# Four transformer sublayers in one launch: the first two pairs' weights in six pieces, two token queues, and the value weights' low parts on another engine

## The chip, the cores and the metric

The kernel runs on the 8 cores of one Trainium2 chip, in one launch. Two cores share one batch element: both compute the first two sublayers for all of its 256 tokens, and each computes the last two for its own 128 tokens. The cores exchange nothing. The metric is the device time in microseconds of the slowest core; it is compared as the median of several runs.

On each core five engines run their own instruction streams and wait for one another by semaphores: TensorE (PE; PEld is its weight load), VectorE (DVE), ScalarE (ACT), GpSimd (POOL), and SyncE (SP), which here only issues transfers. Each engine works strictly in the order in which its instructions are written, so one that waits holds back all behind it.

## What is computed

The reference is a chain of four sublayers with residuals, each behind a layer norm, on x of 4 x 256 x 256 in fp32:

```
x = x + attention0(layernorm(x))    # 16 heads of 128: q, k, v = x W^T; softmax(mask(q k) / sqrt(128)) v; W_O
x = x + ffn0(layernorm(x))          # fp8-rounded weights, silu(gate) * up, down
x = x + attention1(layernorm(x))    # one head of 256 with a tanh-gated bias
x = x + ffn1(layernorm(x))          # Hadamard transforms around silu(gate) * up, down
```

The change is wholly in the first sublayer. For each head the scores are masked to the lower triangle, divided by sqrt(128), passed through softmax, applied to v, and the 16 heads' results are multiplied by W_O and summed.

## The kernel before

**Tiles and pairs.** The 256 tokens are two tiles of 128 rows. The 16 heads are worked in 8 pairs (p = 0 to 7); the three projections of a pair are called which = 0, 1, 2 for q, k, v, and n = 3p + which numbers them. Matrix products of full fp32 accuracy are made as three products of parts: each operand is split into a high part (a rounded copy, type fp32r, made by ScalarE with `copy`, line 742) and a low part (the operand minus its high part). The weights' low parts are made by GpSimd in `w_lo` (line 1293, its subtraction is line 1291), the tokens' and the projections' low parts by VectorE (`lo`, line 987).

**Loads.** SP issues every load, in the order of lines 347 to 375. The weights of q, k and v of a pair lie side by side (768 KB). Pair 0 comes in three pieces, one for each of q, k, v, with a semaphore each (`loaded_first`); pairs 1 and later come whole into three slots. `mask_f`, `vecs`, the output weights `wo` (256 KB a pair), a half of the fp8 weights (`q8_raw`), `rows` and `had` follow. From p = 3 on each load waits until GpSimd has made the low parts of the pair that had the slot, and each `wo` load until `o_lo` has freed its slot.

**The first pair.** TensorE runs 14 warming products, turns the tokens (`turn_tokens`), and projects pair 0 (`proj_tile`, products at line 384). Then come the scores of both heads (`scores`, line 452 starts each), the projections of pair 1, the turning of the first head's softmax (`turn`, line 463), the value projection, and `attend`. ScalarE's order is: the three high parts of pair 0, the tokens' high parts (`ln_hi`), the first high part of pair 1, and then in turn a projection's high part (`proj_part`) and one of pair 1's. VectorE's order is the layer norm, the tokens' low parts, three small operations on `vecs` (`cam`, `su_neg`, `wscale`, lines 1119 to 1123), and then proj_part, `maxima` (mask, scale and row maximum, line 1054) and `sums` (the reciprocal of the row sums, `rinv`, line 1062). proj_part(p, 1) makes `k_lo` and last `k_first`, on which the scores of the pair wait. GpSimd's order is the six low parts of pairs 0 and 1, `o_lo(0)`, the normalisation of both heads (`normalise`, line 1311, two instructions a head), and the first two low parts of pair 2.

**The loop** over p = 1 to 6 repeats this with the next pair's projections between, and the rest of the program follows it.

## Time and profile before

| | us |
|---|---|
| runs | 151.12, 138.59, 138.47 |
| median | 138.59 |
| the profiled execution | 137.92 |
| its slowest core's span (core 4) | 136.1 |
| spans of the eight cores | 133.6 to 136.1 |
| busy on core 4: PE, DVE, ACT, POOL | 125.6, 91.2, 88.9, 80.8 |

The span is the time from a core's first instruction to its last; the profiled execution's own time is longer by what lies around the span. All rows of the trace count their times from the start of the core's span, and each row is of core 4 unless its group says otherwise. An engine's busy time says how much it worked, not whether the end waited for it; that is read from the chain of waits and from the idle times ahead of single instructions.

### The profile page before, as it was taken

What the parts mean: (1) busy time and instruction counts of PE and PEld (TensorE: products, weight loads), DVE (VectorE), ACT (ScalarE), POOL (GpSimd) and SP (SyncE); (2) the same over time, 40 slices, a digit from 0 to 9 for tenths busy, and PEclk for the clock granted to TensorE, in tenths of its full rate; (3) what the DMA queues carried; (4) which work ended last, traced back from release to release, by engine and by line L of the source; (5) the groups of instructions that cost most, each with busy time, mean ns of one, the idle gap of its engine ahead of it and who ended that gap; (6) DMA issues with size and microseconds to landing.
All of it is one profiled execution on the core that took longest, in us unless ns stands there. A gap on an engine that the chain in (4) does not pass through costs nothing.

```text
span 136.1 us, 2617 instructions; the slowest of 8 cores (133.6 to 136.1 us)
## 1 busy us (share of the span) xinstructions
PE 125.6 (92%) x878; PEld 109.4 (80%) x878; DVE 91.2 (67%) x297; ACT 88.9 (65%) x242; POOL 80.8 (59%) x89
## 2 busy tenths in 40 slices
PE   5939499999999999999999989989999999899992
PEld 2429499989999999999999968739977976538990
DVE  2722565787778969789787585665749569595741
ACT  3152765899898898888967476575574433788540
POOL 0082972769898778496689983039960796007300
PEclk9999869999999999999999999999999999999999
DMA  3899999950799999950200000000000000000001
GB/s 101 171 269 323 353 284 368 335 194 8 246 284 270 323 306 342 336 217 5 77 2 2 0 0 5 0 0 0 0 5 0 0 0 0 0 0 0 7 0 39
DMA packets 4477, 16.57 MB, mean 122 GB/s; under 512 B 624, under 2 KB 1392, under 8 KB 3824
## 3 DMA queue, kind: packets, MB, share of 16 engines
q1 hardware_dynamic: 4464, 16.41, 38.4%
q8 instruction: 7, 0.11, 0.3%
q14 instruction: 6, 0.05, 0.1%
HBM read 16.28 MB, written 0.13 MB: 121 GB/s over the span
## 4 chain that ended last, share of the span: by engine, by line
PE 73%; DVE 8%; DMA 6%; ACT 4%; POOL 3%; SPq 2%; issue 2%; POOLq 0%; DVEq 0%
PE bank_pj L384 23%; PE bank_o L384 13%; DMA qkv_raw<-in_qkv 6%; PE bank_s L384 6%; PE bank_t L463 4%; PE bank_z L384 4%; PE bank_s L452 3%; PE bank_pj L585 3%; PE bank_pj L714 3%; PE bank_m L384 2%; POOL wqkv_lo L1291 2%; PE bank_z L479 2%; PE bank_z L714 2%; PE bank_m L714 1%; PE bank_pj L664 1%
## 5 line engine op out<-in xcount | busy, mean ns | idle before, releaser
L1291 POOL TENSOR_TENSOR wqkv_lo<-qkv_raw,wqkv_hi 128x512 fp32r<-128x512 f32 x24 | 30.4, 1289 | 16.7 <-ACT wqkv_hi L742 16.7
L384 PE MATMUL bank_pj<-xt_hi,wqkv_hi 128*128 128x256 f32 x64 | 19.0, 304 | 2.3 <-ACT xt_hi L742 2.3
L742 ACT ACTIVATE wqkv_hi<-qkv_raw 128x512 fp32r<-128x512 f32 x24 | 14.4, 624 | 6.6 <-DMA qkv_raw<-in_qkv 6.6
L796 ACT ACTIVATE prob<-prob,nbias 128x128 f32<-128x128 f32 (+1 forms) x32 | 14.2, 447 | 5.8 <-DVE nbias L1054 5.8
L384 PE MATMUL bank_pj<-xt_hi,wqkv_lo 128*128 128x256 f32 x64 | 17.9, 287 | 0.0
L384 PE MATMUL bank_pj<-xt_lo,wqkv_hi 128*128 128x256 f32 x64 | 17.9, 287 | 0.0
L1311 POOL TENSOR_SCALAR probn<-prob,rinv 128x128 f32<-128x128 f32 (+1 forms) x30 | 12.5, 428 | 6.8 <-DVE rinv L1062 6.6
L384 PEld LDWEIGHTS bank_pj<-xt_hi,wqkv_hi 128*128 128x128 f32 x64 | 12.4, 197 | 2.5 <-ACT wqkv_hi L742 2.5
L1054 DVE CUSTOM_DVE_ANT_0 prob<-bank_s,mask_f 128x128 f32<-128x128 f32 (+1 forms) x32 | 10.1, 356 | 6.2 <-PE bank_s L384 6.2
L384 PEld LDWEIGHTS bank_pj<-xt_lo,wqkv_hi 128*128 128x128 f32 x64 | 12.4, 196 | 0.0
L384 PEld LDWEIGHTS bank_pj<-xt_hi,wqkv_lo 128*128 128x128 f32 x64 | 12.2, 194 | 0.0
L1291 POOL TENSOR_TENSOR wo_lo<-wo_raw,wo_hi 128x512 fp32r<-128x512 f32 x8 | 10.3, 1292 | 0.0
L987 DVE TENSOR_TENSOR k_lo<-bank_pj,k_hi 128x512 fp32r<-128x512 f32 (+1 forms) x10 | 6.4, 637 | 5.1 <-ACT k_hi L742 5.0
L1291 POOL TENSOR_TENSOR wqkv_lo<-wd_a,wqkv_hi 128x512 fp32r<-128x512 f32 x3 | 3.8, 1275 | 9.2 <-ACT wqkv_hi L742 9.2
L452 PE MATMUL bank_s<-k_first,q_first 128*128 128x128 f32 x32 | 7.2, 309 | 1.7 <-DVE k_first L1037 1.7
L742 ACT ACTIVATE pt_hi<-bank_t 128x256 fp32r<-128x256 f32 x15 | 5.7, 378 | 4.0 <-PE bank_t L463 4.0
L463 PE MATMUL bank_t<-ident,probn 128*128 128x128 f32 x45 | 7.5, 275 | 0.8 <-DVE probn L1179 0.5
L384 PE MATMUL bank_o<-wo_hi,z_hi 128*128 128x256 f32 x28 | 8.1, 289 | 0.0
L987 DVE TENSOR_TENSOR pt_lo<-bank_t,pt_hi 128x256 fp32r<-128x256 f32 x15 | 6.3, 419 | 2.7 <-ACT pt_late L742 2.6
L384 PE MATMUL bank_pj<-wqkv_hi,xt_hi 128*128 128x256 f32 x28 | 8.0, 285 | 0.0
L384 PE MATMUL bank_o<-wo_hi,z_lo 128*128 128x256 f32 x28 | 7.9, 283 | 0.0
L384 PE MATMUL bank_pj<-wqkv_hi,xt_lo 128*128 128x256 f32 x28 | 7.9, 283 | 0.0
(269 smaller groups left out, 413.4 us busy)
## 6 DMA issues: line engine op xcount, KB each, us to landing
qkv_raw<-in_qkv SPq DMA_DIRECT2D x7, 768.0 KB, 13.6
q_raw<-in_q SPq DMA_DIRECT2D x2, 1152.0 KB, 12.3
wo_raw<-in_wo SPq DMA_DIRECT2D x8, 256.0 KB, 7.6
ug<-in_ug SPq DMA_DIRECT2D x1, 2048.0 KB, 12.0
l1w<-in_l1w SPq DMA_DIRECT2D x1, 1280.0 KB, 12.7
wd_a<-in_wd SPq DMA_DIRECT2D x1, 1024.0 KB, 13.7
qkv_raw<-in_qkv SPq DMA_DIRECT2D x3, 256.0 KB, 5.0
rows<-in_rows SPq DMA_DIRECT2D x1, 512.0 KB, 14.1
```

The source lines that it names most:

```text
L384: mm = nc.tensor.matmul(dst, lhs, rhs, start=start and n == 0, stop=stop and n == len(pairs) - 1)
L452: nc.tensor.matmul(bank[:, 0:P], q_first[:, slot, h, :], k_first[:, slot, h, :], start=True, stop=False)
L463: mm = nc.tensor.transpose(bank_turn(u)[:, n * P:(n + 1) * P], probn[:, u % 2, n * P:(n + 1) * P], ident[:, :])
L479: mm = nc.tensor.matmul(bank[:, z0 + P:z0 + SEQ], v_late[:, p % 2, h, :], pt_late[:, u % 2, :], start=False, stop=h == 1 or last)
L585: mm = nc.tensor.matmul(bank[:, g * SEQ:(g + 1) * SEQ], w[:, k, c, :], x[:, k, :], start=n == 0 and k == 0 and g == 0, stop=n == 1 and k = ...
L714: mm = nc.tensor.matmul(bank[:, g * P:(g + 1) * P], ug[:, k, c, g, :], xs[:, 1 + k, :], start=k == 0 and g == 0, stop=k == KC - 1 and g == 1)
L742: return nc.scalar.activation(dst, src, ACT.Copy, **kw)
L796: a = nc.scalar.activation(prob[:, u % 2, cs], prob[:, u % 2, cs], ACT.Exp, bias=nbias[:, u, qt:qt + 1], scale=-1.0, accum_out=rsum[:, u, ...
L987: return nc.vector.tensor_tensor(dst, src, f32(hi), ALU.subtract)
L1054: a = nc.vector.tensor_tensor_reduce(prob[:, u % 2, cs], bank_s[u % 2][:, cs], mask_f[:, (1 - qt) * P:2 * P], -INV_SQRT_DH, 3e38, ALU.add, ...
L1291: return nc.gpsimd.tensor_tensor(dst, src, f32(hi), ALU.subtract)
L1311: a = nc.gpsimd.tensor_scalar(probn[:, u % 2, cs], prob[:, u % 2, cs], rinv[:, u, qt:qt + 1], 1.0, ALU.mult, ALU.mult)
```

## The change

- **Loads.** SP issues the first token tile, then six pieces: q, k and v of pair 0 and q, k and v of pair 1 (`loaded_second` are the new semaphores). ScalarE issues the second token tile and `ident` as its own first instructions. On SP mask and vecs wait for the second piece to land, pair 2's weights for the fourth, and both first `wo` loads and the first half of q8 for the sixth. `rows` and `had` are issued late, behind the weights of pair 7.
- **Low parts.** w_lo(0, 2) and w_lo(1, 2), the value weights of pairs 0 and 1, move from GpSimd to VectorE (semaphore `wqkv_split_dve`); `weights_split(n)` names the semaphore and count on which a reader of projection n's weights waits.
- **Orders.** ScalarE makes a high part of pair 1 ahead of each projection's high part of pair 0, takes pair 2's high parts and `o_hi(0)` between the parts of pair 1, and `o_hi(1)` ahead of the first fp8 copy. VectorE's operations on vecs stand behind pt_part(0, 0), ahead of proj_part(1, 1), and the last two on `cam` move from ahead of the loop to the end of its step p = 2. GpSimd makes w_lo(2, 0), w_lo(2, 1), o_lo(0) and w_lo(2, 2) behind both normalisations of pair 0.
- **Warming.** 13 products in place of 14 at the start, and two behind the turning of the tokens. The table load of ScalarE reads `ones_b` in place of `ident`.

```diff
...
 C1 = I1 // P
-WARMING = 14
-WARM_LN2, WARM_LN3, WARM_LN4 = 1, 1, 2
+WARMING = 13
+WARM_LN1, WARM_LN2, WARM_LN3, WARM_LN4 = 2, 1, 1, 2
...
-            return loaded_qkv[p % QKV_SLOTS], 16 * (p // QKV_SLOTS + (p % QKV_SLOTS != 0))
+            return loaded_qkv[p % QKV_SLOTS], 16 * (p // QKV_SLOTS + (p % QKV_SLOTS == 2))
+        def weights_split(n):
+            if n in (2, 5):
+                return wqkv_split_dve, n // 3 + 1
+            return wqkv_split, n + 1 - (n > 2) - (n > 5)
...
         def _(sp):
-            for t in range(NT):
-                sp.dma_start(xres[:, t, :], x_v[:, t, :]).then_inc(loaded_x[t], 16)
-            sp.dma_start(ident[:, :], mats_in[:, M_ID:M_ID + P]).then_inc(loaded_ident, 16)
-            for n in range(3):
-                sp.dma_start(qkv_raw[:, 0, n, :], qkv_in[0, :, n * W_PART:(n + 1) * W_PART])\
-                    .then_inc(loaded_first[n], 16)
+            sp.dma_start(xres[:, 0, :], x_v[:, 0, :]).then_inc(loaded_x[0], 16)
+            for p in range(2):
+                for n in range(3):
+                    sp.dma_start(qkv_raw[:, p, n, :], qkv_in[p, :, n * W_PART:(n + 1) * W_PART])\
+                        .then_inc((loaded_first, loaded_second)[p][n], 16)
+            sp.wait_ge(loaded_first[1], 16)
             sp.dma_start(mask_f[:, :], mats_in[:, M_MASK:M_MASK + 2 * P]).then_inc(loaded_mask, 16)
             sp.dma_start(vecs[:, :], vecs_in).then_inc(loaded_vecs, 16)
-            for p in (1, 2):
-                sp.dma_start(qkv_raw[:, p, :, :], qkv_in[p]).then_inc(loaded_qkv[p], 16)
-                sp.dma_start(wo_raw[:, p - 1, :], wo_in[p - 1]).then_inc(loaded_wo[p - 1], 16)
+            sp.wait_ge(loaded_second[0], 16)
+            sp.dma_start(qkv_raw[:, 2, :, :], qkv_in[2]).then_inc(loaded_qkv[2], 16)
+            sp.wait_ge(loaded_second[2], 16)
+            for p in range(WO_SLOTS):
+                sp.dma_start(wo_raw[:, p, :], wo_in[p]).then_inc(loaded_wo[p], 16)
             half = PAIRS // 2
             sp.dma_start(q8_raw[:, 0:half, :], q8_in[:, 0:half, :]).then_inc(loaded_q8[0], 16)
-            sp.dma_start(rows[:, :, :], rows_in).then_inc(loaded_rows, 16)
-            sp.dma_start(had[:, :], mats_in[:, M_H:M_H + P]).then_inc(loaded_had, 16)
             later = [(q8_raw[:, half:, :], q8_in[:, half:, :], loaded_q8[1]), (ug[:, :, :, :, :], ug_in, loaded_ug),
-                     (wd_a[:, :, :], wd_in, loaded_wd), (l1w[:, :, :, :], l1w_in, loaded_l1w)]
+                     (wd_a[:, :, :], wd_in, loaded_wd), (l1w[:, :, :, :], l1w_in, loaded_l1w),
+                     (rows[:, :, :], rows_in, loaded_rows)]
             for p in range(3, PAIRS):
-                sp.wait_ge(wqkv_split, 3 * (p - QKV_SLOTS) + 3)
+                sp.wait_ge(*weights_split(3 * (p - QKV_SLOTS) + 2))
+                if p == QKV_SLOTS:
+                    sp.wait_ge(*weights_split(1))
                 sp.dma_start(qkv_raw[:, p % QKV_SLOTS, :, :], qkv_in[p]).then_inc(loaded_qkv[p % QKV_SLOTS], 16)
...
                     sp.dma_start(dst, src).then_inc(done, 16)
+            sp.dma_start(had[:, :], mats_in[:, M_H:M_H + P]).then_inc(loaded_had, 16)
             p = PAIRS - 1
...
                 n = 3 * p + which
-                pe.wait_ge(*((wqkv_split, n + 1) if n else (wqkv_hi_done, 1)))
+                pe.wait_ge(*(weights_split(n) if n else (wqkv_hi_done, 1)))
                 before = [m for m in range(n) if bank_proj(m) is bank_proj(n)]
...
             turn_tokens(0)
+            keep_warm(bank_o, WARM_LN1)
             for which in range(3):
...
-                nc.scalar.activation(table[:, :], ident[:, 0:1], func)
+                nc.scalar.activation(table[:, :], ones_b[:, 0:1], func)
...
                     return
-                if p == 0:
-                    act.wait_ge(loaded_first[which], 16)
+                if p < 2:
+                    act.wait_ge((loaded_first, loaded_second)[p][which], 16)
                 else:
...
-            act.wait_ge(loaded_ident, 16)
+            act.dma_start(xres[:, 1, :], x_v[:, 1, :]).then_inc(loaded_x[1], 16)
+            act.dma_start(ident[:, :], mats_in[:, M_ID:M_ID + P]).then_inc(loaded_ident, 16)
+            act.wait_ge(ones_ready, 1)
             load_table(ACT.Exp)
...
             ln_hi(0)
-            w_hi(1, 0)
             for which in range(3):
+                w_hi(1, which)
                 proj_part(0, which)
-                if which < 2:
-                    w_hi(1, which + 1)
+            exps(0, 0)
+            exps(0, 1)
+            w_hi(2, 0)
+            proj_part(1, 0)
+            w_hi(2, 1)
+            pt_part(0, 0)
+            proj_part(1, 1)
+            o_hi(0)
+            w_hi(2, 2)
+            pt_part(0, 1)
+            proj_part(1, 2)
             act.wait_ge(cam_arg, 1)
             nc.scalar.activation(cam[:, 1:2], cam[:, 0:1], ACT.Exp, scale=-1.0).then_inc(cam_exp, 1)
-            o_hi(0)
-            exps(0, 0)
-            exps(0, 1)
-            proj_part(1, 0)
-            pt_part(0, 0)
-            proj_part(1, 1)
-            w_hi(2, 0)
-            pt_part(0, 1)
-            proj_part(1, 2)
-            w_hi(2, 1)
             for p in range(1, PAIRS - 1):
...
                 if p == 1:
+                    o_hi(1)
                     fp8_magnitude()
...
                     fp8_magnitude()
-                w_hi(*((p + 2, 0) if p >= 2 else (2, 2)))
+                w_hi(p + 2, 0)
                 proj_part(p + 1, 1)
-                if p == 1:
-                    o_hi(1)
-                    w_hi(3, 0)
                 w_hi(p + 2, 1)
...
             ln_lo(0)
-            v.wait_ge(loaded_vecs, 16)
-            nc.vector.scalar_tensor_tensor(out=cam[:, 0:1], in0=vec(V_W1), scalar=0.5, in1=vec(V_W0),
-                                           op0=ALU.mult, op1=ALU.add).then_inc(cam_arg, 1)
-            nc.vector.tensor_scalar(su_neg[:, :], vec(V_SU + 1), -1.0, None, ALU.mult)
-            nc.vector.tensor_scalar(wscale[:, :], vec(V_WUP, 2 * C1), 1.0 / 16, None, ALU.mult).then_inc(cam_done, 1)
+            def w_lo(p):
+                v.wait_ge(wqkv_hi_done, 3 * p + 3)
+                lo(wqkv_lo[:, p, 2, :, :], two(qkv_raw[:, p, 2, :]), wqkv_hi[:, p, 2, :, :]).then_inc(wqkv_split_dve, 1)
+            w_lo(0)
             proj_part(0, 0)
...
             proj_part(0, 2)
+            w_lo(1)
             sums(0, 1)
...
             pt_part(0, 0)
+            v.wait_ge(loaded_vecs, 16)
+            nc.vector.scalar_tensor_tensor(out=cam[:, 0:1], in0=vec(V_W1), scalar=0.5, in1=vec(V_W0),
+                                           op0=ALU.mult, op1=ALU.add).then_inc(cam_arg, 1)
+            nc.vector.tensor_scalar(su_neg[:, :], vec(V_SU + 1), -1.0, None, ALU.mult)
+            nc.vector.tensor_scalar(wscale[:, :], vec(V_WUP, 2 * C1), 1.0 / 16, None, ALU.mult).then_inc(cam_done, 1)
             proj_part(1, 1)
             pt_part(0, 1)
-            v.wait_ge(cam_exp, 1)
-            step(nc.vector.tensor_scalar(cam[:, 2:3], cam[:, 1:2], 1.0, None, ALU.add))
-            nc.vector.reciprocal(cam[:, 3:4], cam[:, 2:3]).then_inc(cam_done, 1)
             for p in range(1, PAIRS - 1):
...
                         fp8_next()
+                if p == 2:
+                    v.wait_ge(cam_exp, 1)
+                    step(nc.vector.tensor_scalar(cam[:, 2:3], cam[:, 1:2], 1.0, None, ALU.add))
+                    nc.vector.reciprocal(cam[:, 3:4], cam[:, 2:3]).then_inc(cam_done, 1)
             p = PAIRS - 1
...
             for p in range(2):
-                for which in range(3):
+                for which in range(2):
                     w_lo(p, which)
-            o_lo(0)
             normalise(0, 0)
...
             w_lo(2, 1)
+            o_lo(0)
+            w_lo(2, 2)
             for p in range(1, PAIRS):
...
                 normalise(p, 1)
-                if p <= 2:
-                    w_lo(p + 1, 2)
                 if p in (1, PAIRS - 1):
                     o_lo(p)
-                for which in range(2 if p == 1 else 3):
+                for which in range(3):
                     w_lo(p + 2, which)
```

## Rows read from the trace of the kernel before

**Rows 1.** Spans of the cores.
```profile
core 0: 134.5 us, clock 0.999
...
core 4: 136.1 us, clock 0.985
```

**Rows 2.** Chain that ended last: shares by engine, then pieces (start, us, what).
```profile
PE 73%; DVE 8%; DMA 6%; ACT 4%; POOL 3%; SPq 2%; issue 2%; POOLq 0%; DVEq 0%
...
4.48 8.32 DMA qkv_raw<-in_qkv
...
14.25 0.49 ACT k_hi L742
...
28.47 1.43 PE bank_pj L384 x12
```

**Rows 3.** Timeline: start, us, engine, line, operation, count [idle before <-releaser].
```profile
8.50 0.63 ACT L742 ACTIVATE wqkv_hi<-qkv_raw 128x512 fp32r<-128x512 f32 x1 [0.29 <-DMA qkv_raw<-in_qkv]
...
9.55 0.71 PE L384 MATMUL bank_pj<-xt_hi,wqkv_hi 128*128 128x256 f32 x4 [2.34 <-ACT xt_hi L742]
...
15.84 0.65 PE L452 MATMUL bank_s<-k_first,q_first 128*128 128x128 f32 x2 [1.73 <-DVE k_first L1037]
...
24.19 0.49 PE L452 MATMUL bank_s<-k_first,q_first 128*128 128x128 f32 x2
```

**Rows 4.** Timeline of core 0's TensorE: first scores of pairs 0 and 1.
```profile
15.45 0.49 PE L452 MATMUL bank_s<-k_first,q_first 128*128 128x128 f32 x2 [1.56 <-DVE k_first L1037]
...
22.61 0.39 PE L452 MATMUL bank_s<-k_first,q_first 128*128 128x128 f32 x2
```

**Rows 5.** Stretch with PEclk third from last; then core 7's timeline.
```profile
15.00:20.00 5.00, 4.16 (x22) 4.16 (x23) 2.96 (x14) 3.07 (x12) 4.25 (x5) 0.66 0.99 313
...
15.62 0.49 PE L452 MATMUL bank_s<-k_first,q_first 128*128 128x128 f32 x2 [2.10 <-DVE k_first L1037]
```

**Rows 6.** Stretches; the last columns are PEclk, DMA share, GB/s.
```profile
3.00:4.50 1.50, 1.50 (x5) 0.54 (x4) 1.34 (x7) 0.20 (x1) 0.00 (x0) 1.00 0.68 105
4.50:8.00 3.50, 2.71 (x12) 1.22 (x10) 1.64 (x9) 1.05 (x2) 0.83 (x1) 1.00 0.98 224
8.00:13.00 5.00, 3.45 (x29) 3.48 (x30) 1.64 (x5) 1.57 (x5) 2.92 (x3) 1.00 0.97 303
```

**Rows 7.** Timeline of SP's issues: pair 0's three pieces, pair 2's weights.
```profile
2.11 1.38 SPq L351 DMA_DIRECT2D qkv_raw<-in_qkv  x3
...
5.43 0.62 SPq L356 DMA_DIRECT2D qkv_raw<-in_qkv  x1
```

**Rows 8.** Timeline: z_lo of pair 0, and the product that needs it.
```profile
28.75 0.68 DVE L987 TENSOR_TENSOR z_lo<-bank_z,z_hi 128x512 fp32r<-128x512 f32 x1
...
29.73 0.28 PE L384 MATMUL bank_o<-wo_hi,z_hi 128*128 128x256 f32 x1
```

**Rows 9.** Timelines of cores 0 and 7; then core 4, one tile, min/median/max ns.
```profile
8.16 3.77 POOL L1291 TENSOR_TENSOR wqkv_lo<-qkv_raw,wqkv_hi 128x512 fp32r<-128x512 f32 x3 [7.71 <-DVE normed L1026]
...
9.75 0.96 DVE L1119 SCALAR_TENSOR_TENSOR cam<-vecs 128x1 f32<-128x1 f32 x1
...
10.69 1.27 DVE L1123 TENSOR_SCALAR wscale<-vecs 128x16 f32<-128x16 f32 x1
...
10.35 0.16 DVE L1123 TENSOR_SCALAR wscale<-vecs 128x16 f32<-128x16 f32 x1
...
L987 DVE TENSOR_TENSOR wo_lo<-qkv_raw,wo_hi x6: 274/280/936, 125.8 to 131.3; 128x128 fp32r<-128x128 f32 x6
```

**Rows 10.** Timelines of core 0's VectorE, GpSimd and ScalarE behind its first scores.
```profile
18.55 0.41 DVE L1040 COPY v_late<-bank_z 128x256 f32<-128x256 f32 x1
...
18.42 1.71 POOL L1311 TENSOR_SCALAR probn<-prob,rinv 128x128 f32<-128x128 f32 x4 [0.27 <-DVE rinv L1062]
...
18.91 0.36 ACT L742 ACTIVATE q_hi<-bank_pj 128x256 fp32r<-128x256 f32 x1
...
20.39 0.27 ACT L742 ACTIVATE pt_late<-bank_t 128x128 f32<-128x128 f32 x1
```

**Rows 11.** The page's DMA issues: count, KB each, median us to landing.
```profile
qkv_raw<-in_qkv SPq DMA_DIRECT2D x7, 768.0 KB, 13.6
```

More of the change, by code:

```diff
@@ L241, in build_program @@
         loaded_first = [sem(f"loaded_first{n}") for n in range(3)]
+        loaded_second = [sem(f"loaded_second{n}") for n in range(3)]
         loaded_qkv = [sem(f"loaded_qkv{n}") for n in range(QKV_SLOTS)]
@@ L260, in build_program @@
         wqkv_split = sem("wqkv_split")
+        wqkv_split_dve = sem("wqkv_split_dve")
         wo_hi_done = sem("wo_hi_done")
```

## The prediction

> **What bounds the kernel now.** I read the spans of the cores first, then the chain of waits, then the timeline of each engine up to 32 us. The slowest core, core 4, spans 136.1 us and core 0 spans 134.5 [rows 1]; the profiled execution took 137.92 us, so 1.8 us lie around the span, and the median of the runs is 138.59, 0.67 above it. All sums below are made against core 4's span and then set against that median.
>
> The chain of waits has one long DMA step, the second pair's weights, issued at 4.48 and 8.32 us under way; that is the whole 6% that the page gives to DMA on the chain, so no later load sets the end. Behind it ScalarE makes the high parts, and only then k_hi of the first pair, at 14.25 [rows 2]. The first scores product starts at 15.84; call that moment S0. The projections that feed it began at 9.55, and those waited 2.34 us for xt_hi, which stands in ScalarE's order behind the third piece of the first weights, high part at 8.50 [rows 3]. So the start is set twice by landings of weights. The scores of the second pair (S1) start at 24.19 on core 4 and at 22.61 on core 0: 8.35 and 7.16 us behind S0 [rows 3, 4]. Core 4 spent part of that at the lower clock [rows 5]. From S1 to the end both cores take 111.9 us (136.1 - 24.19 and 134.5 - 22.61). TensorE is the bound there: in the loop twelve products take 1.43 us, 0.12 each [rows 2]. The change edits almost nothing behind S1, so the question is when S1 starts.
>
> **Weights in pieces, gated.** With a piece per part, ScalarE takes w_hi(1, 0) when that piece lands, and no longer holds q_hi and k_hi back for all 768 KB. If nothing waits for the second pair, k_hi comes when the second projection ends: 9.55, 23 steps of 0.12, the last product's 0.28 and 0.04, so 12.63; from k_hi to the first scores are 1.59 us [rows 2, 3], hence S0 = 14.22 against 15.84, a gain of 1.62 us even where the first weights land no earlier. The middle piece must be there by about 12.1. The first 768 KB moved at 224 GB/s [rows 6], so the next 512 KB behind 8.48 take 2.3 us and land at 10.8: cover 1.3 us, and nothing is charged.
>
> **One token tile per queue.** Two issues (one x and ident) leave SP's queue ahead of the first weights; three issues take 1.38 us, so the first weights' issue moves up from 2.11 by 0.92 us at most [rows 7]. Against this, from 3.0 to 4.5 us only 105 GB/s moved although the requests were out [rows 6]; if that lull ends at a fixed time, the gain is nothing. I take 0.5, between the ends, as no row tells them apart. The Trainium skill, DMA: Bandwidth & Descriptors (section Issuing engines are not separate DMA queues), says that DMAs of all issuing engines run on the same DMA engines and interleave, and that issuing from several saves only issue time; as the bytes ahead of the third piece stay the same, by it the term would be near 0 and the sum 138.9, and no row of before has two queues to show it. The two issues cost ScalarE 0.46 us each, as on SP, ahead of its first copy, hidden by its wait for the first piece.
>
> **WARM_LN1, one warming less.** Some 0.4 us fewer ahead and 0.8 more in the idle 2.34 us of [rows 3]: nothing, as TensorE waits there anyway. It lessens the idle time ahead of the projections.
>
> **Value weights' low parts on VectorE.** Two low parts of 128x512 cost VectorE about 0.65 us each (z_lo, of that size, takes 0.68 [rows 8]) and leave GpSimd (1.26 each, 3.77 for three [rows 9]). The first falls into VectorE's wait for q_hi and costs nothing. The second, w_lo(1), stands ahead of sums(0, 1), and here a row decides. Three operations with small operands in SBUF show it: on core 0, while GpSimd ran three w_lo back to back from 8.16 (boundaries near 9.4, 10.7 and 11.9), cam took 0.96 us and wscale 1.27, each until one of GpSimd's operations ended; on core 7 wscale took 0.16 with GpSimd done; and a 128x128 low part with both inputs in SBUF took 0.94 where its like take 0.28 [rows 9]. So such an operation of VectorE waits out GpSimd's current instruction, and GpSimd's next one starts at the same boundary. The Trainium skill, SBUF — State Buffer (section Who interferes with whom), calls this an exclusive lock that whichever engine issues first holds for the whole instruction; the trace agrees that it is held (1.27 against 0.16), but if VectorE were the first at the second boundary the loss worked out below would be 0.7 and the sum 137.1, while on core 0 GpSimd was the first.
>
> The change moves just these three (cam, su_neg, wscale) from a place where VectorE waited anyway to one between pt_part(0, 0) and proj_part(1, 1), that is ahead of k_first, on which S1 waits. On core 0's times (S0 at 15.45) [rows 4, 10]: v_late ends 18.96; w_lo(1) waits for the second half of the first normalise (a pair is 0.86 of the 1.71 us, so 19.28) and ends at 19.93. rinv of the second head comes then, and its normalise runs 20.17 to 21.02. GpSimd's next is w_lo(2, 0), whose high part ScalarE has made ahead of q_hi: 21.0 to 22.27, then w_lo(2, 1) to 23.55. ScalarE takes w_hi(2, 0) (0.52) ahead of q_hi and w_hi(2, 1) ahead of pt_hi, so pt_late starts at 20.49 in place of 20.39 and pt_lo runs 20.80 to 21.22. So cam arrives at 21.15, 0.15 behind the start of w_lo(2, 0): it waits until 22.27, and wscale until 23.55. k_lo and k_first (0.6 and 0.4) then end near 24.5, and S1 starts at 24.57 against 22.61: **1.96 us lost**. TensorE idles 1.9 us there.
>
> **The clock.** Core 4 idled 1.73 us ahead of S0 and then fell to 0.5 of full speed (mean 0.66 over 15 to 20 us), core 7 idled 2.10 and did not fall [rows 3, 5]. On core 4 the fall cost 8.35 - 7.16 = 1.19 us. The idle time ahead of S0 goes (scores start 0.4 us behind the projections), a gain of 1.19; the new one of 1.9 us is of the same length, and eight cores can draw it. I charge 0.9, bounds 0 and 1.19.
>
> **Order of o_hi, o_lo.** o_hi(1) now stands ahead of the fp8 copy and z_part(0): z_lo, 28.75 to 29.43, is 0.52 later, past 29.73 where TensorE needs it [rows 8]: 0.3 us, bounds 0 and 0.35. o_lo(0) and w_lo(2, 2) ahead of normalise(1, 0) end before it is due, if S1 is late as above; rows and had are loaded later but read past 80 us; the third and later pairs gain 576 KB of queue ahead of them. wo of the third pair, and the fifth pair's weights behind it, now wait on SP for o_lo(0), which comes some 4 us later; as no load behind 4.48 is on the chain [rows 2], I put this at nothing, and were that cover gone it would show as rival 3 does, one for one. The last two operations on cam move from ahead of the loop into a step where VectorE is not the bound, as the chain shows (8%) [rows 2]. All these at nothing.
>
> **Sum.** -1.62 - 0.5 + 1.96 - 1.19 + 0.9 + 0.3 = -0.15 us: 138.59 becomes **138.4 us**, no change. Chance 0.55. Its own range, with the bounds of the terms, is 137.0 to 139.4.
>
> **Rivals.**
> 1. cam comes before w_lo(2, 0). The margin is 0.15 us on times that I know to 0.2. Then wscale alone waits for one operation, S1 loses 0.75 us and TensorE idles under 1 us, so no clock is charged: -1.62 - 0.5 + 0.75 - 1.19 + 0.3 = -2.3: 136.3. For it the small margin, against it that ScalarE's two copies delay pt_lo. 0.17.
> 2. None of the three waits, as GpSimd starts w_lo(2, 0) over 0.2 us later than I work out. S1 is bound by TensorE as on core 0 now; o_lo(0) and w_lo(2, 2) then hold normalise(1, 0) some 0.4 us: -1.62 - 0.5 - 1.19 + 0.3 + 0.4 = -2.6: 136.0, and 135.5 with the whole 0.92. 0.17.
> 3. **Slower:** the third pair's weights come late. They are issued when the second pair's first piece lands, near 9.2, in place of 5.43 [rows 7]. ScalarE asks for them ahead of q_hi of the second pair, at S0 + 3.5 = 17.2, and every microsecond past that is on the path. A 768 KB load took 13.6 us at the median [rows 11]: landing 22.8, 5.6 us late, in place of the 1.96 and of the clock's 0.9: 141.1, and over 2% slower with another 0.3 us. Against it: only 664 KB lie ahead of it, some 2.5 us at 303 GB/s [rows 6], so that it would land near 15. 0.06.
> 4. The change doesn't bring S0 forward, as the middle piece comes only past 13.6. 512 KB would have to take 5.1 us, at the 105 GB/s of the early lull; rows at 224 and 303 GB/s speak against it. Then 1.96 + 0.3 are lost with nothing gained: 140.9. 0.05.
>
> **Range and chances.** 135.6 to 139.4 holds cases 1 and 2 but for their ends, and the likeliest; left out are rivals 3 and 4 and the fastest part of 2, under 2 in 10. A change under 2% (135.8 to 141.4) can't be told from none here. Faster takes half of rivals 1 and 2, which lie around 135.8 once the first weights' term may be 0.92: 0.17. Slower takes most of rival 3 and a little of 4: 0.05. The rest, 0.78, is the same.
>
> **What would show it.** S0 near 13.7 to 14.2 on core 4's like; first high part of the second pair near 9.5; wscale over 1 us and S1 some 9 us behind S0, with TensorE idle ahead of it for k_first; a granted clock of 0.5 behind S1 on some cores. Were wscale 0.16 us long and S1 7.2 us behind S0, the likeliest case falls and rival 2 stands. A ScalarE wait for qkv_raw over 1 us at w_hi(2, 0) would be rival 3.

## The result and the profile after

149.23 us (median of 4 runs, 149.09 to 149.6) against 138.53 for the kernel before: ratio 1.0796 [1.0733, 1.0859], so slower by 8%, where 138.4 and "no change" was forecast. The profiled execution took 149.09 us. The time of a run is that of its slowest core; some runs hold a pair of cores at a low clock and others don't, so below the ends of cores are compared at like clock, and where runs are counted, all are.

The spans of the cores come first, and they are the finding (compare [rows 1]):

```profile
core 0: 147.1 us, clock 0.829
core 1: 147.0 us, clock 0.830
core 2: 137.6 us, clock 0.988
core 3: 135.6 us, clock 0.997
core 4: 147.2 us, clock 0.830
core 5: 147.3 us, clock 0.830
core 6: 134.9 us, clock 0.998
core 7: 135.0 us, clock 1.000
```

Two pairs of cores, (0, 1) and (4, 5), are 9.4 to 12.4 us longer than the four others, and their mean clock is 0.83. The four others end at 134.9 to 137.6 us, the cores of the kernel before at 133.6 to 136.1. In the other three runs the low cores are 0 to 3; 2 and 3; 2 to 5: whole pairs each time. The page of the slowest core shows that the low clock is no passing dip:

```profile
span 147.3 us, 2622 instructions; the slowest of 8 cores (134.9 to 147.3 us)
...
PE   6959998999999999999999999989999999899992
...
PEclk9999888888888888888888888888888888888888
```

PEclk is 9 in the first four slices only. The stretches below are of core 0, then of core 3; the third column from the end is the granted clock:

```profile
core 0 of [0, 1, 2, 3, 4, 5, 6, 7], span 147.1 us
...
10.00:13.50 3.50, 3.50 (x31) 3.49 (x30) 1.71 (x4) 2.02 (x4) 2.83 (x2) 1.00 0.85 143
14.00:18.00 4.00, 4.00 (x30) 4.00 (x31) 2.38 (x12) 2.31 (x10) 0.83 (x2) 0.81 1.03 330
...
36.00:48.00 12.00, 12.00 (x92) 12.00 (x92) 10.05 (x31) 9.37 (x30) 7.85 (x11) 0.81 0.98 328
60.00:130.00 70.00, 68.85 (x402) 58.64 (x402) 44.27 (x144) 39.62 (x105) 38.49 (x39) 0.81 0.04 10
...
core 3 of [0, 1, 2, 3, 4, 5, 6, 7], span 135.6 us
...
36.00:48.00 12.00, 12.00 (x102) 11.78 (x101) 10.43 (x32) 10.23 (x30) 7.99 (x12) 1.00 0.99 295
```

Between 13.5 and 14 us, as the projections of the first pair give way to its scores, the clock of cores 0, 1, 4 and 5 goes from 1.00 to 0.81 (0.8125 in the records) and stays there. The level is neither the full 2.4 GHz nor the half of [rows 5]. With TensorE busy through 36 to 48 us on both cores, core 0 gets 92 products done and core 3 102.

The steps that the prediction was made of can be read on core 3, at full clock (TensorE, then VectorE, then GpSimd; start, us):

```profile
14.33 0.49 PE L464 MATMUL bank_s<-k_first,q_first 128*128 128x128 f32 x2 [0.31 <-DVE k_first L1049]
...
19.61 0.36 PE L396 MATMUL bank_pj<-wqkv_hi,xt_hi 128*128 128x256 f32 x1 [0.66 <-DVE q_first L1046]
...
23.16 0.49 PE L464 MATMUL bank_s<-k_first,q_first 128*128 128x128 f32 x2 [0.97 <-DVE k_first L1049]
...
19.99 0.94 DVE L1148 SCALAR_TENSOR_TENSOR cam<-vecs 128x1 f32<-128x1 f32 x1
...
20.92 1.26 DVE L1152 TENSOR_SCALAR wscale<-vecs 128x16 f32<-128x16 f32 x1
22.10 0.68 DVE L999 TENSOR_TENSOR k_lo<-bank_pj,k_hi 128x512 fp32r<-128x512 f32 x1
...
19.62 2.53 POOL L1310 TENSOR_TENSOR wqkv_lo<-qkv_raw,wqkv_hi 128x512 fp32r<-128x512 f32 x2
```

S0 is at 14.33 with 0.31 us of idle ahead of it, where [rows 3, 4] have 1.73 and 1.56. cam and wscale each last until one of GpSimd's two low parts ends, and S1 follows 8.83 us behind S0, against 7.16.

### The profile page after: what moved, and what is told of

Same layout as the page of the kernel before. It is cut to its first block, busy times and chain, and to the rows that moved or that the text cites. A ratio compares the mean times of both kernels' runs of the same rounds, so it can differ in the third digit from the quotient of the medians.

```text
span 147.3 us, 2622 instructions; the slowest of 8 cores (134.9 to 147.3 us)
## 1 busy us (share of the span) xinstructions
PE 139.1 (94%) x879; PEld 122.4 (83%) x879; DVE 93.1 (63%) x299; ACT 89.4 (61%) x242; POOL 78.4 (53%) x87
## 4 chain that ended last, share of the span: by engine, by line
PE 87%; DMA 4%; DVE 3%; ACT 2%; issue 1%; SPq 1%; DVEq 0%
PE bank_pj L396 27%; PE bank_o L396 14%; PE bank_s L396 6%; PE bank_z L396 4%; DMA qkv_raw<-in_qkv 4%; PE bank_t L475 4%; PE bank_s L464 3%; PE bank_pj L598 3%; PE bank_pj L727 3%; PE bank_z L491 2%; PE bank_m L396 2%; PE bank_pj L529 2%; PE bank_z L727 2%; PE bank_m L727 1%; PE bank_pj L677 1%; PE bank_z L529 1%
## 5 line engine op out<-in xcount | busy, mean ns | idle before, releaser
L1310 POOL TENSOR_TENSOR wqkv_lo<-qkv_raw,wqkv_hi 128x512 fp32r<-128x512 f32 x22 | 28.2, 1304 | 12.1 <-DVE normed L1038 6.1
L1330 POOL TENSOR_SCALAR probn<-prob,rinv 128x128 f32<-128x128 f32 (+1 forms) x30 | 12.4, 425 | 17.8 <-DVE rinv L1074 17.7
L396 PE MATMUL bank_pj<-xt_hi,wqkv_hi 128*128 128x256 f32 x64 | 20.0, 320 | 1.8 <-ACT xt_hi L755 1.8
L809 ACT ACTIVATE prob<-prob,nbias 128x128 f32<-128x128 f32 (+1 forms) x32 | 14.2, 445 | 8.5 <-DVE nbias L1066 8.5
L396 PE MATMUL bank_pj<-xt_lo,wqkv_hi 128*128 128x256 f32 x64 | 18.8, 302 | 0.0
L396 PE MATMUL bank_pj<-xt_hi,wqkv_lo 128*128 128x256 f32 x64 | 18.8, 301 | 0.0
L396 PEld LDWEIGHTS bank_pj<-xt_hi,wqkv_hi 128*128 128x128 f32 x64 | 13.7, 217 | 2.3 <-ACT wqkv_hi L755 2.3
L396 PEld LDWEIGHTS bank_pj<-xt_lo,wqkv_hi 128*128 128x128 f32 x64 | 13.7, 217 | 0.0
L396 PEld LDWEIGHTS bank_pj<-xt_hi,wqkv_lo 128*128 128x128 f32 x64 | 13.6, 216 | 0.0
L475 PE MATMUL bank_t<-ident,probn 128*128 128x128 f32 x45 | 8.6, 306 | 0.0
L396 PE MATMUL bank_o<-wo_lo,z_hi 128*128 128x256 f32 x28 | 8.5, 304 | 0.0
L396 PE MATMUL bank_pj<-wqkv_lo,xt_hi 128*128 128x256 f32 x28 | 8.5, 304 | 0.0
## 6 DMA issues: line engine op xcount, KB each, us to landing
l1w<-in_l1w SPq DMA_DIRECT2D x1, 1280.0 KB, 10.4
```

The lines of the kernel that those rows point to most:

```text
L396: mm = nc.tensor.matmul(dst, lhs, rhs, start=start and n == 0, stop=stop and n == len(pairs) - 1)
L475: mm = nc.tensor.transpose(bank_turn(u)[:, n * P:(n + 1) * P], probn[:, u % 2, n * P:(n + 1) * P], ident[:, :])
L809: a = nc.scalar.activation(prob[:, u % 2, cs], prob[:, u % 2, cs], ACT.Exp, bias=nbias[:, u, qt:qt + 1], scale=-1.0, accum_out=rsum[:, u, ...
L1310: return nc.gpsimd.tensor_tensor(dst, src, f32(hi), ALU.subtract)
L1330: a = nc.gpsimd.tensor_scalar(probn[:, u % 2, cs], prob[:, u % 2, cs], rinv[:, u, qt:qt + 1], 1.0, ALU.mult, ALU.mult)
```

## The experiments

Most of these runs went to one chip, here B; the last three groups to others, C, D and E. On which chip the result was taken isn't recorded. "Early" is a stretch at 0.8125 that begins at 13 to 21.5 us, "late" one that begins behind that. A pair is two cores (0 and 1, 2 and 3, ...); the records show their falls within 0.3 us of each other on each core's own time. A run without a trace has only mean clocks; there a pair counts as at the level where both are under 0.98 (one stretch at 0.5 alone leaves 0.985 or more). That misses a pair which is at the level for less than some 14 us (0.02 x 135 / 0.1875).

**Is it the idle ahead of the first scores? Filled in the kernel before.**

```
 for which in range(3):
     proj_tile(0, which)
+for i in range(12):
+    nc.tensor.matmul(bank_o[:, 0:SEQ], xt_hi[:, i % KC, 0:P], xt_hi[:, i % KC, :], start=True, stop=True)
```

> The kernel before with one thing added: 12 products of the split tokens with themselves (128x256, results never read) on TensorE between the projections of pair 0 and the first scores, so that the 1.56 to 2.1 us of idle there [rows 3, 4] are filled with about 1.4 us of work. Nothing of the change is in it. Theory A (the lasting clock of 0.8125 comes to a pair of cores when TensorE on both goes from the projections into the scores without that idle): it shows here too, on the pairs of which no core is at half clock then, and those cores end 11 to 13 us later, at 146 to 148 us. Theory B (it comes from what else the change moves: loads, VectorE, GpSimd, ScalarE): no more often than in the kernel before, 137 to 139.5 us; a core whose clock is at 0.5 then pays 1.4 us for the products.

Measured: 1.0013 [0.9976, 1.005], but the level was on 20 of 20 pairs of cores 0 to 3 in ten runs, against 16 of 78 in the 39 runs of the kernel before on this chip; in the trace all four pairs fell early. One run stayed low, at 148.5 us with cores 0 to 3 at 0.84 to 0.85. Theory A was right on the fall and wrong on the time: the early falls of the trace last 6 to 15 us, not to the end.

**The same with ones.** `keep_warm(bank_o, 7)` in the same place.

> The kernel before with its idle ahead of the first scores filled again, now by 7 products of ones with ones (128x512, 0.21 us each), the products that it warms the clock with, in place of 12 of token data. If TensorE's unbroken work as such brings the clock to 0.8125 (theory A), cores 0 to 3 show the level as with token data, in nearly every run against one in five of the kernel before, the first fall at 17 to 21 us. If it is what the products switch (rival F: operands that are all alike draw little), the level on cores 0 to 3 stays as rare as in the kernel before. The time is 139 to 140.5 us either way.

Measured: 139.62 us (138.97 before); the level on 4 of 12 pairs of cores 0 to 3. Here is the stretch behind the first scores, of core 0 filled with token data:

```profile
18.00:24.00 6.00, 6.00 (x46) 5.85 (x46) 4.16 (x15) 3.70 (x12) 3.42 (x6) 0.81 1.02 345
```

And of core 1 filled with ones:

```profile
18.00:24.00 6.00, 5.88 (x50) 5.67 (x50) 4.31 (x15) 4.20 (x15) 3.44 (x7) 1.00 0.99 342
```

TensorE is about as busy in both, the clock is not the same. So the kind of products counts, not that TensorE is occupied, as rival F had it. That their values decide isn't shown by this pair alone: the ones are bf16 and the token data fp32r, and no run filled the idle with changing bf16 data. The Trainium skill, TensorE: Matmul & The Clock Gate (section Seeing it yourself), tells of a peak-current limiter that takes a whole die to 13/16 of the clock (1.95 GHz) once three of its cores run dense products, and that operands of all ones don't trip it. The measured 0.8125 is that level, and 4 of 12 against 20 of 20 fits the part on operands. The extent differs: in the result cores 0 and 1 are at 0.83 and cores 2 and 3 of their die (cores 0 to 3) at 0.988 and 0.997, and in 13 runs of the kernel before on chip D, with all eight cores at work, no core's mean clock is under 0.97.

**The kernel before, for its trace.**

> The kernel before itself, to have its trace beside those of its variants: on this chip the granted clock of cores 0 to 3 shows 0.8125 in about one in five runs of it, of cores 4 to 7 in four of five. If an unbroken stretch of TensorE work into the first scores brings the first fall (theory A), the stretches at 0.8125 here begin behind 35 us, as in the changed kernel with the pause (39 to 42 us), and none begins at 17 to 21 us. If the fall has nothing to do with that idle, some begin at 17 to 21 us here too. The ratio is 1 within 1%.

Measured: 138.04 us; no pair fell early, one for 3.5 us at 57 us. As expected of theory A.

**The pause put back into the changed kernel.** ScalarE copies three times into a bank nobody reads, TensorE waits for it:

```
+pe.wait_ge(paused, 3)                      # ahead of scores(0, 0)
+for i in range(3):                         # ScalarE, behind proj_part(0, 2)
+    if i:
+        act.wait_ge(paused, i)
+    copy(bank_o[:, :], ones_b[:, :]).then_inc(paused, 1)
```

> The changed kernel with one thing added: TensorE waits ahead of the first scores for three copies of 128x512 on ScalarE (into a bank nobody reads), some 2 us of idle in the place where the kernel before has 1.56 to 2.1 us [rows 3, 4]. Theory A (without this idle the clock of a pair of cores falls to 0.8125): on cores 0 to 3 the level is as rare as in the kernel before, S0 is at 15.8 to 16.3 us, cores at full clock end 2 us later than in the changed kernel, at 136.6 to 137.6 us. Theory B (it comes from the loads or from the other engines' new order): as many pairs have the level as in the changed kernel, and the time is 2 us above that.

Measured: 142.87 us, 1.0323 [1.0251, 1.0395]. The first scores on core 2's timeline:

```profile
15.68 0.49 PE L465 MATMUL bank_s<-k_first,q_first 128*128 128x128 f32 x2 [2.23 <-ACT bank_o L757]
```

And stretches of the same core, with its clock at 1.00 behind the scores and 0.91 in the mean of 36 to 48 us:

```profile
18.00:24.00 6.00, 4.87 (x40) 4.47 (x38) 5.43 (x12) 5.40 (x18) 4.64 (x7) 1.00 0.67 217
36.00:48.00 12.00, 12.00 (x96) 11.78 (x95) 10.53 (x35) 9.66 (x30) 8.68 (x12) 0.91 1.00 327
```

The early fall is gone on all four pairs, but 10 of 12 pairs of cores 0 to 3 still met the level: in the trace at 39 to 42 us on three pairs. And five of eight cores fell to 0.5 behind the pause; cores 2 and 3 did neither and stayed at 1.00 to 42 us. Theory A holds for the early fall only; what brings the late one the pause doesn't tell.

**The warm products.** WARM_LN1 = 0, WARMING = 14.

> The changed kernel without its two new warm products behind the transposes of the first tokens, with 14 instead of 13 at the start as in the kernel before. Theory A (the missing idle ahead of the first scores): nothing changes, 0.8125 on one or two pairs in every run, 148.5 to 150 us. Rival C (the two products start TensorE's dense work so much earlier that the clock falls): 0.8125 is gone, and the time is 137 to 139 us, the cores of the changed kernel that kept full clock having ended at 134.7 to 138 us.

Measured: 1.005 [1.0, 1.01], the level on 14 of 20 pairs of cores 0 to 3: rival C falls.

**The loads alone**, put into the kernel before (the gates and orders of the rest as there):

```
-for t in range(NT):
-    sp.dma_start(xres[:, t, :], ...)       # and ident
+sp.dma_start(xres[:, 0, :], ...)           # tile 1 and ident from ScalarE's queue
...
-    sp.dma_start(qkv_raw[:, 1, :, :], qkv_in[1]).then_inc(loaded_qkv[1], 16)
+for n in range(3):
+    sp.dma_start(qkv_raw[:, 1, n, :], ...).then_inc(loaded_second[n], 16)
```

> The kernel before with the loads alone changed: pair 1's weights in three pieces, the second token tile and the identity issued by ScalarE, and ScalarE splitting each piece as it lands; every engine's order of work, VectorE's, GpSimd's and the gates of the later loads as before. By the first two terms of the prediction (-1.62 and -0.5 us) S0 is at 13.9 to 14.4 us and S0 to S1 stays at 7.1 to 7.2 us, so cores at full clock end 1.2 to 2.1 us before those of the kernel before, at 132.6 to 133.4 us. Rival (mask, vectors and pair 2's weights crowd the pieces): S0 at 15 us or later. Theory A of the clock (the idle ahead of S0 shrinks to 0.3 us) has 0.8125 on cores 0 to 3 in most runs, time 137 to 138.5 us; theory B (the other engines' new order brings it) has it in one run of five there.

Measured: 137.63 us against 138.97, early falls on three of four pairs, the level on 7 of 10 pairs of cores 0 to 3; one run at 145.35. Its gain and its falls are both there without any of the new orders.

**Where S0 to S1 goes: cam, su_neg, wscale.** The three, and ScalarE's exponential of cam, behind sums(1, 1) and z_part(0).

> The changed kernel with cam, su_neg and wscale on VectorE (and ScalarE's exponential of cam) moved from ahead of the k parts of pair 1 to behind the softmax sums of pair 1, so past S1. Theory of the prediction (they wait there for GpSimd's low parts of pair 2's weights and put S1 off by 1.7 us with the value weights' low part): S0 to S1 falls from 8.83 us to 7.2 to 7.9 us, and the cores at full clock end 0.9 to 1.6 us earlier unless the three meet GpSimd at their new place, where each can cost up to 1.27 us [rows 9]. Rival (S1 goes by ScalarE or GpSimd, the three are hidden): S0 to S1 stays within 0.2 us of 8.83. On the clock: theory A has 0.8125 as often as in the changed kernel (148 to 150 us); rival D (VectorE's and GpSimd's waits in this stage bring it) has it rarer.

Measured: 0.9915 [0.9863, 0.9966]. S0 to S1 fell to 8.03 us, with the clock at 0.8125 from 18.5 us on every core. VectorE's k_first ends 6.8 us behind S0 there (20.85 - 14.03 on core 1), in the changed kernel 8.8 (23.11 - 14.33 on core 3), and TensorE no longer waits for it ahead of S1.

**And pair 1's value weights back on GpSimd.**

> The kernel of the experiment on cam, su_neg and wscale (there S0 to S1 was 8.04 us at full clock, of 8.86 with the three in place), and pair 1's value weights' low part back on GpSimd, ahead of the first normalise, where GpSimd stands idle for 3.5 us in the changed kernel. Theory of the prediction (that low part on VectorE waits for GpSimd too and is the rest of the delay): S0 to S1 falls to 7.2 us as in the kernel before, and cores at full clock end at 132.8 to 133.4 us, 2 us ahead of the changed kernel's. Rival (GpSimd's own work, now longer by 1.5 us, holds normalise back): S0 to S1 stays at 8 us or grows.

Measured: 0.9942 [0.9901, 0.9983]. S0 to S1 is about 7.69 us on the two cores at full clock and 8.03 on those at the level: the same as in the run before it, whose 8.04 the expectation wrongly calls full clock. Core 1, at full clock, on TensorE's timeline:

```profile
13.50 0.49 PE L464 MATMUL bank_s<-k_first,q_first 128*128 128x128 f32 x2 [0.31 <-DVE k_first L1049]
...
21.20 0.39 PE L464 MATMUL bank_s<-k_first,q_first 128*128 128x128 f32 x2
```

VectorE's q_lo starts 4.37 us behind S0 with w_lo(1) ahead of it and without (18.40 - 14.03 on core 1 of the run before, 17.87 - 13.50 here). So w_lo(1) on VectorE costs nothing, and the three small operations are the whole of 8.83 - 7.69 = 1.14 us. The last 0.53 down to 7.16 stands in its trace (ScalarE, then TensorE, core 1):

```profile
16.96 0.61 ACT L755 ACTIVATE wqkv_hi<-qkv_raw 128x512 fp32r<-128x512 f32 x1
17.48 0.36 ACT L755 ACTIVATE q_hi<-bank_pj 128x256 fp32r<-128x256 f32 x1
...
18.77 0.36 PE L396 MATMUL bank_pj<-wqkv_hi,xt_hi 128*128 128x256 f32 x1 [0.65 <-DVE q_first L1046]
```

ScalarE makes w_hi(2, 0) ahead of q_hi, so q_first comes late and TensorE waits 0.65 us for the bank. No run took this apart; it is read, not shown.

**ScalarE's o_hi(1) back behind the k part of pair 2.**

> The kernel with cam, su_neg and wscale behind the softmax sums of pair 1 and pair 1's value weights' low part on GpSimd, and besides ScalarE's high part of pair 1's output weights back behind the k part of pair 2, where the kernel before has it. The prediction put 0.3 us on its place ahead of z_part(0); S1 to S2 measures 8.23 us at full clock with it there (7.87 in the kernel before). If that term is right, S1 to S2 falls to 7.85 to 7.95 us and cores at full clock end 0.3 us earlier, at 133.4 to 134.2 us; rival (the extra time is GpSimd's new order): S1 to S2 stays at 8.2 us. The level 0.8125 stays as it was; time 137.2 to 138.3 us.

Measured: 138.91 us (138.97 before), one run at 148.25. S1 to S2 is 7.89 us on cores 4 to 7, where the kernel without this edit has 8.32 with the level over the same stretch: 0.43 us for a term of 0.3. The two cores at full clock end at 133.5 and 133.7.

**The changed kernel on chip B.**

> The changed kernel itself, beside its variants on one chip. If the level 0.8125 is the change's own (theory A, no idle ahead of the first scores, or theory B, the other engines' new order), pairs of cores have it more often than in the kernel before on the same chip, and the time is above the kernel before by what the level takes: 140 us where it lasts some 15 us at a time, 149 us where it lasts to the end. If it is the chip's and not the change's (rival E), both kernels have it equally and the ratio is within 1% of 1.

Measured: 139.9 us, 1.0141 [0.9954, 1.0327], the level on 7 of 8 pairs of cores 0 to 3, never to the end.

**On chip C: the changed kernel, the loads alone, the orders alone** (the last is the changed kernel with the loads and warm products of the kernel before).

> The changed kernel again, on the same chip, for an interval. Theory (on cores at full clock its gain ahead of S0 and its loss between S0 and S1 cancel, and what is left is the clock): cores at full clock end at 134.7 to 135.8 us like those of the kernel before, 0.8125 is on nearly every pair of cores 0 to 3, ratio 1.005 to 1.015, and some runs stay at 0.8125 to the end, at 146 to 150 us. Rival: the time of the step with the result (149 us in four runs of four) is the kernel's own, and comes again here in most runs.

> The kernel before with the loads alone changed, as run once already (137.4 to 138.1 us beside 138.4 to 139.5 of the kernel before, one run at 145.35 us with cores 0 to 3 at 0.86): more runs of it, for an interval and for how often the clock stays at 0.8125 to the end. Theory: cores at full clock gain 1.4 us, cores with the new stretches at 0.8125 give 1 us or more of it back; ratio 0.985 to 0.995, and about one run in eight at 144 us or more. Rival: no run of that kind again, the first one was chance.

> The changed kernel with the loads of the kernel before (one transfer for pair 1's weights, both token tiles and the identity on SyncE's queue, no gates, 14 warm products at the start and none behind the transposes): the new orders of VectorE, GpSimd and ScalarE alone. S0 is at 15.5 to 16.5 us with 1.5 to 2.5 us of idle ahead of it, S0 to S1 8.8 to 8.9 us, so cores at full clock end at 136.3 to 137.5 us, 2 us behind the kernel before. On the clock: if the loads bring the fall, by taking the idle away (theory A), no stretch at 0.8125 begins at 17 to 21 us; and those that begin at 39 to 45 us are as rare on cores 0 to 3 as in the kernel before (16 of 78 pairs of cores in its runs). If the new orders bring the late ones, as the changed kernel with the pause has them (10 of 12 pairs), they are in most runs here. Time 138.5 to 141 us.

Measured: 142.22, 141.56 and 144.58 us, and 143.5 before. On this chip cores 0 to 3 are at the level for 51 us and more at a time in the traces of all three (the mean clock of the kernel before there is 0.88 to 0.91), cores 4 to 7 hardly ever. Spans of the changed kernel:

```profile
core 3: 139.5 us, clock 0.914
core 4: 135.5 us, clock 1.000
...
die 0 (median of its cores): 139.7 us, clock 0.911
die 1 (median of its cores): 135.2 us, clock 1.000
```

So here the changed kernel's median is 0.991 of the kernel before. The ratio of the loads alone, 141.56 / 143.5 = 0.987, is as expected; the two other expectations of the time miss, as they took chip B's clock for granted. One run of the orders (178.96 us, clocks down to 0.66) and one of the loads (155.78, down to 0.76) stand far out, and nothing here explains them. The orders alone, of which no early fall was expected, fell early on one pair of cores 0 to 3: the one of which neither core had idled over 0.36 us ahead of S0.

**On chip D: the same three and the pause.**

> The changed kernel once more, because the chip decides much: on one chip 0.8125 came in stretches of 4 to 20 us on all pairs of cores (139.9 us, 139.2 before), on another it lay on cores 0 to 3 in both kernels and on cores 4 to 7 in neither (142.2 us, 143.5 before), in the result it lasted to the end in the changed kernel alone (149.2 us, 138.5 before). Theory (the change itself is worth less than 1 us of either sign, the rest is when and where the chip lowers the clock): cores at full clock end at 134.7 to 135.8 us here too, and the time follows the clock of the slowest pair: 135 us plus 0.10 to 0.11 us for each us at 0.8125. Rival (some other loss of the change): a core at full clock ends later than 136.5 us.

> The kernel before with the loads alone changed, beside the changed kernel on one chip. Theory (the loads take the idle ahead of the first scores away, and that alone brings the early fall): where the changed kernel has 0.8125 from 13 to 21 us on, this one has it too, on as many pairs of cores; its time is 1 to 2 us below the changed kernel's, since S0 to S1 is 7.2 us instead of 8.85. Rival (the new orders bring the fall): here the level is as rare as in the kernel before, 136.5 to 138 us.

> The changed kernel with the loads of the kernel before, beside the two others on one chip. Theory: the idle of 1.5 to 2.5 us ahead of S0 is back on cores at full clock, the early fall rare, and cores at full clock end at 136 to 137.7 us. Rival (the new orders bring the fall): the level is on as many pairs of cores as in the changed kernel.

> The changed kernel with TensorE's wait for three copies of ScalarE ahead of the first scores, beside the others on one chip. Theory: no stretch at 0.8125 begins before 21 us, as in its first run, but from 35 us on they come on the pairs of cores that the chip lowers anyway; cores at full clock end at 137.6 us. Rival: where the changed kernel falls early, this one falls early too, since the order of the other engines brings it.

Measured: before 138.1 us; changed 137.48, 0.9971 [0.9932, 1.001]; loads 147.49 (one run of four at 135.41); orders 139.93, 1.0132 [1.0085, 1.0179]; pause 141.17, 1.0213 [1.0158, 1.0269]. This chip does what the result did: cores 0 and 1 at 0.83 and the run at 147 to 153 us in 2 of 10 runs of the changed kernel, 3 of 4 with the loads alone, 1 of 4 with the pause, in none of 4 with the orders alone and none of 13 of the kernel before. The profiled runs had no fall to 0.8125, but the mean clocks of the low ones date theirs: 0.829 to 0.832 with the changed kernel and the loads alone make the level last from about 13 to 15 us to the end, so those falls are early. The low run with the pause had 0.824 on both cores, which makes it last from about 18 us where one stretch at 0.5 went ahead of it, from 27 where two did. These are estimates from clock and span alone. If the first holds, a fall came early in spite of the idle. The first scores of pairs 0 and 1 on TensorE's timeline, with the loads alone (core 1):

```profile
14.53 0.49 PE L455 MATMUL bank_s<-k_first,q_first 128*128 128x128 f32 x2 [0.31 <-DVE k_first L1042]
...
21.70 0.39 PE L455 MATMUL bank_s<-k_first,q_first 128*128 128x128 f32 x2
```

And with the orders alone (core 2):

```profile
15.72 0.49 PE L462 MATMUL bank_s<-k_first,q_first 128*128 128x128 f32 x2 [2.00 <-DVE k_first L1045]
...
24.57 0.49 PE L462 MATMUL bank_s<-k_first,q_first 128*128 128x128 f32 x2 [0.98 <-DVE k_first L1045]
```

The loads move S0, the orders move S1, each by itself. The cost of the level that the first expectation names, 0.10 to 0.11 us for each us, is too high: core 0 of the result lost 147.1 - 135.3 = 11.8 us in 133 us of it, 0.09.

**A break of ones behind the loads alone**, `keep_warm(bank_o, 5)` ahead of scores(0, 0), on chip E.

> The kernel before with the loads alone changed, and 5 products of ones with ones (128x512, 0.21 us each) on TensorE between the projections of pair 0 and the first scores, where 0.31 us of idle are left: 1.07 us of work that switches little, a net 0.75 us. Theory (the early fall to 0.8125 needs an unbroken stretch of products of changing data, and ones break it as idle does: 4 of 12 pairs of cores 0 to 3 with 1.5 us of ones, 20 of 20 with token data): the level is rarer than with the loads alone (10 of 18 pairs of cores 0 to 3 on two chips, lasting to the end on one pair in 3 of 4 runs of the last), S0 is at 14.6 to 15 us, cores at full clock end at 133.8 to 134.4 us, and the time where no pair falls is 136 to 136.9 us, below both kernels. Rival (1.07 us of ones is too short a break): as many pairs at 0.8125 as with the loads alone, 137.5 to 148.5 us.

Measured: 139.52 us against 140.37. On this chip all pairs of cores 0 to 3 meet the level in both kernels, and with the break all four pairs fell early (18.5 to 20.3 us). On the fall this is as the rival had it: the break kept none away here. The loads alone didn't run on this chip, so what they would do there without the break is open.

**All traces together** (the two runs with products of ones left out, since they broke the stretch with another kind of work). In 21 pairs one core or both idled 1.34 to 2.87 us ahead of S0: none fell early. In 51 pairs neither idled over 1.2 us: 30 fell early. The chips weigh in differently: on B it is 0 of 8 against 23 of 28, on D no trace has a fall with the idle (7 pairs) or without (9).

| cores whose clock was 0.997 or more | how many | median end, us |
|---|---|---|
| before | 162 | 134.5 |
| loads alone | 49 | 133.2 |
| orders alone | 32 | 136.9 |
| changed | 134 | 135.3 |

## Why the prediction was wrong, step by step

- **The clock, the step that failed.** The sum had -1.19 for the fall to 0.5 that goes and +0.9 for one behind the new idle, both passing and both at the level of [rows 5]. In the result two pairs fell to 0.8125 as the first scores began; the level lasted to the end and cost 11.8 us, against a range that ended at 139.4. That much the trace shows, and no rival had it. The idle that the sum struck out as pure gain had kept such falls rare: 0 early falls in 21 traced pairs with it, 30 in 51 without, and 20 of 20 pairs of cores 0 to 3 at the level on chip B when it alone was filled. That its loss set off the lasting falls is argued, not shown: filling it alone was tried on chip B only, where the early falls mostly pass (one run of ten took 148.5 us). In the runs of the result and of chip D taken together, 9 of 18 of kernels without the idle took 147 us or more, and 2 of 25 of kernels with it. One of these two is the row that could have warned: a run of the kernel before took 151.12 us, a time that no step of the sum explains (its clocks aren't on record).
- **The two terms of 0.5.** -1.19 was right in kind: on cores 4 to 7 of chip C, 23 of 44 cores of the kernel before show a half-clock stretch (mean clock 0.985 to 0.988) and 0 of 44 of the changed one, and the slowest of the four ends at 136.3 and 135.5 us at the median. +0.9 was wrong: the new idle is 0.66 and 0.97 us, in two pieces, in place of 1.9 in one, and in the traces of the changed kernel no core falls to 0.5 between S0 and the last microseconds.
- **Weights in pieces, -1.62.** S0 at 13.57 to 14.33 us on seven cores, forecast 13.7 to 14.2 (core 2, at half clock from 10.4 us, 16.22). Right; the loads alone do it.
- **One token tile per queue, -0.5.** The third piece lands at 8.1 us (mean of eight cores) in place of 8.3 in the result, 0.2 earlier; on chip B, at 8.0 with the new loads (seven traces) and 8.5 with the old ones (three), it is 0.5. So the value taken was nearer than the 0 drawn from the rule cited there. With the first term the loads were to give 2.1 us from core 4's 15.84. The S0 of cores not at half clock ahead of it moves by 1.6 in the median, from 15.62 in the kernel before to 14.0 in the result, and cores at full clock end 1.3 us earlier with the loads alone.
- **The lock, +1.96.** Right in mechanism, cam 0.94 and wscale 1.26 us; S0 to S1 is 8.83 where 9.1 was forecast. Of the 1.67 us, 1.14 are the three operations, none is w_lo(1), and 0.53 stands with a wait for q_first that the sum did not price.
- **o_hi(1), +0.3.** 0.43. With the lock, the orders were to cost 2.26 us; between loads alone and changed, 135.3 - 133.2 = 2.1.
- **The range.** The bounds that the terms name add up to 136.8 to 139.3, not to the 137.0 to 139.4 given as their own; the measured time lies far outside either. In rival 3, 664 KB at 303 GB/s take 2.2 us, not 2.5, which changes nothing.
- **Rivals 1 and 2** fall with cam's 0.94; 3 and 4 with S0 and with pair 2's weights, which ScalarE never waited for. Rival 3 named the right side for a wrong reason.

Where no pair falls, as in 8 of 10 runs on chip D, the changed kernel takes 137.2 to 139.0 us beside 138.1 before: the rest of the sum stands to about 1 us. Part of that is luck, as errors cancel: the loads gave less than their 2.1, and the 0.9 for the new idle didn't come.

**Open.** Why a chip lets a pair fall or not, and how long it holds it (mostly 3 to 27 us on B, over 50 on C, to the end on D and in the result); what brings the late falls, from 34 us on, which the pause doesn't prevent; and what began the fall of the one low run with the pause on chip D, at some 18 or 27 us, of which there is no trace. The test that would settle the trigger, the idle filled and nothing else on a chip that stays low to the end, wasn't run.

## What to carry to other kernels

An idle stretch ahead of a critical step may be part of what keeps the clock up: price its removal at the lower clock too, and look at the granted clock of every core, and of several runs, before adding up microseconds. Split such a change: here the loads are worth 1.3 us and the new orders cost 2.1, and only cores at like clock show it. Small operations with operands in SBUF don't belong on VectorE's path to TensorE while GpSimd runs long ones; three of them cost 1.14 us here.

The loads alone are the best version where the clock holds (135.41 us on D; 137.63 on B and 141.56 on C, below both kernels), but on D they fell in three runs of four, so no version found beats both kernels on every chip.

## What the runs showed of the hardware

- A third level of the granted clock, 0.8125, that comes to both cores of a pair at once while others of the die stay at 1.00 (result: cores 0 and 1 from 13.8 us, core 3 not at all). With bf16 ones in place of token data in the idle it is rarer, 4 of 12 pairs against 20 of 20. One pair in one trace (cores 4 and 5, pair 1's value weights back on GpSimd) shows a fourth, 0.949, in place of 1.00.
- A small VectorE operation with operands in SBUF can last until GpSimd's instruction beside it ends: cam 0.94 us and wscale 1.26 in the result, against 0.16 for wscale with GpSimd done [rows 9].
- The kernel before took 138.1 us on chip D, 139.0 to 139.5 on B, 140.4 on E and 143.5 on C, and the sign of the change differs between them: 0.991 of the time before on C (142.22 / 143.5), 1.08 in the result.
